# Second expert stage: block results written in block order and gathered per token, instead of scattered per block

**Trace summary.** One profiled execution on the slowest core, in us unless ns is written; L12 is line 12 of the kernel. 1 busy time (PEld: TensorE's weight loads), 2 busy tenths in 40 slices (PEclk: granted clock), 3 DMA queues, 4 the chain that ended last, 5 costly groups with the idle time before them and its releaser, 6 DMA issues. The chain is left out here.

```text
span 1178.4 us, 22592 instructions
## 1 busy us (share of the span) xinstructions
PE 1060.5 (90%) x8188; PEld 658.8 (56%) x8188; DVE 779.2 (66%) x2357; ACT 572.4 (49%) x1192; POOL 384.5 (33%) x499
## 2 busy tenths in 40 slices
PE   5789899978999899899998989899999999876998
PEld 3447644547765454456665545457777555543455
DVE  6843577567678654567887678572454777969755
ACT  3859435663425633374555266515443154547443
POOL 2445303000001210033666425437776033843000
PEclk9989999998989999999999899999999999977999
DMA  9100000000022030000000000526665400000001
GB/s 375 57 1 3 1 2 1 1 1 1 1 115 119 2 144 1 0 1 3 2 3 2 1 2 2 195 95 209 187 195 155 143 1 2 2 1 0 1 1 36
DMA packets 23485, 60.73 MB, mean 52 GB/s; under 512 B 3681, under 2 KB 12009, under 8 KB 22480
## 3 DMA queue, kind: packets, MB, share of 16 engines
q1 hardware_dynamic: 18864, 48.92, 11.8%
q0 software_dynamic: 4512, 10.37, 3.0%
HBM read 52.95 MB, written 8.29 MB: 52 GB/s over the span
## 5 line engine op out<-in xcount | busy, mean ns | idle before, releaser
L972 ACT ACTIVATE PT<-PS 128x384 f32<-128x384 f32 (+1 forms) x320 | 153.2, 530 | 160.5 <-PE PS L720 116.0
L871 DVE CUSTOM_DVE_ANT_0 junk<-PS,TRI 128x128 bf16<-128x128 f32 (+1 forms) x384 | 111.0, 352 | 2.3 <-PE PS L701 2.3
L701 PE MATMUL PS<-KS,QM 32*128 32x128 f32 (+1 forms) x768 | 90.2, 344 | 8.8 <-ACT PT L972 1.6
L270 PE MATMUL PS<-identb 128*128 128x512 bf16 x366 | 94.3, 396 | 3.7 <-PEq L480 1.1
L701 PEld LDWEIGHTS PS<-KS,QM 32*128 32x128 f32 x768 | 73.7, 184 | 41.2 <-issue 21.9
L720 PE MATMUL PS<-QM,KS 32*128 32x256 f32 (+1 forms) x768 | 88.7, 348 | 0.5 <-ACT PT L972 0.2
L1052 POOL TENSOR_TENSOR OD<-OD 128x256 f32<-128x256 f32 x16 | 11.6, 726 | 234.1 <-DVE OD L931 234.1
L1030 POOL TENSOR_SCALAR_AFFINE_SELECT PT<-PT 128x512 f32<-128x512 f32 x96 | 60.3, 634 | 70.1 <-ACT PT L972 70.1
L790 PE MATMUL PS<-PT,VM 128*32 128x256 f32 (+1 forms) x1024 | 72.7, 359 | 8.4 <-POOL PT L1030 7.8
L1301 POOL TENSOR_TENSOR ROT<-RC,RS 128x512 f32<-128x512 f32 x16 | 20.3, 1269 | 148.5 <-DVE RS L1290 145.8
L720 PEld LDWEIGHTS PS<-QM,KS 32*128 32x128 f32 x768 | 66.0, 184 | 3.3 <-issue 2.7
(11 more groups left out here) (392 smaller groups left out, 2648.4 us busy)
## 6 DMA issues: line engine op xcount, KB each, us to landing
WD<-w2d_in SPq DMA_DIRECT2D x47, 256.0 KB, 3.5
WU<-w2u_in SPq DMA_DIRECT2D x1, 5632.0 KB, 18.5
WA<-wl_in SPq DMA_DIRECT2D x1, 5137.0 KB, 15.1
GB<-gate_rows SPq DMA_DIRECT2D x8, 512.0 KB, 7.8
WU<-chosen SPq DMA_DIRECT2D x16, 256.0 KB, 5.8
WB<-wb_in SPq DMA_DIRECT2D x1, 3208.0 KB, 19.2
WA<-wa_in SPq DMA_DIRECT2D x1, 2560.0 KB, 15.1
WA<-w2s_in SPq DMA_DIRECT2D x6, 384.0 KB, 15.9
```

Source lines behind the costliest of these rows:

```text
L270: pe.matmul(PS[:, bank, :].rearrange("p (a n) -> p a n", a=4), identb[:], identb[:].rearrange("p (a n) -> p a n", a=1).to_broadcast([P, 4, ...
L701: return pe.matmul(PS[:, s, m * T:m * T + n], queries(U, v)[rows, m * P:(m + 1) * P], keys(U, v)[rows, 0:n], start=True, stop=True, skip_g ...
L871: last = dve.tensor_tensor_reduce(junk[:, s, m * P:m * T + P], PS[:, s, m * T:m * T + (m + 1) * P], TRI[:, (1 - m) * P:T], 1.0, NEG, ALU.a ...
L972: act.activation(PT[:, g % 3, st_slot(k), 0:W], PS[:, st_bank(g, k), 0:W], ACT.Exp, scale=scale).then_inc(S["at_exp"], 1)
```

**Old kernel.**

| | before |
|---|---|
| median of 3 runs | 1185.25 us (1182.38 to 1185.63) |
| the profiled execution | 1180.5 us |
| its span in the profile | 1178.4 us |
| granted TensorE clock, mean | 0.967 |
| PE busy | 1060.5 us (90%) |
| DVE busy | 779.2 us (66%) |
| POOL busy | 384.5 us (33%) |
| scatters to `chosen` | 47, mean 1022 ns on POOL |
| gathers of block inputs | 47, mean 984 ns on POOL |

**Computes.**

```python
def _L2_ffn_setup():
    B, S, H = (2, 256, 256)
    E, K = (16, 4)
    I_MOE, I_SH = (176, 704)
# per token (the same mathematics, in this kernel's terms):
# probs = softmax(x @ router); the K largest, normalised, are the gates
# out[token] = sum over k of gate[token, k] * down_e(silu(x @ gate_e) * (x @ up_e)),  e = expert k of token
#            + sigmoid(x @ sh_gate_w) * shared(x)
```

**Change tried.**

`chosen` gets a row for every slot of every block (47 x 128 rows), in block order. SyncE writes each block's YB there with a plain transfer of 128 rows of 1 KB as soon as VectorE has copied it, in a loop with the loads of the down weights. GpSimd no longer scatters; it issues the 47 input gathers one behind another, waits until all block writes have landed, and then issues an indirect gather for each token tile and each rank, which is TT * TOP2 = 32 of them, in the order of the tiles. They read by SLOT, the slot number of each (token, rank) pair, which was computed before too. The plain read-back is gone. `returned(g)` waits for the 8 gathers of its pair of tiles.

```diff
@@ build_decoder
-    chosen = nc.dram_tensor("chosen", [TOP2 * B * T, D], F32, kind="Internal").ap()
+    chosen = nc.dram_tensor("chosen", [NBLK * P, D], F32, kind="Internal").ap()
@@ experts2, sync
-                    for b in range(NBLK - RINGW):
-                        sp.wait_ge(S["down_ps"], d["down_ps"] + routed(b))
-                        weights(b + RINGW)
-                    for j in range(RINGE):
-                        sp.wait_ge(S[f"out_slot{j}"], d[f"out_slot{j}"] + 16 * len(range(j, NBLK, RINGE)))
-                    for g in range(TT // 2):
-                        for k in range(TOP2):
-                            at = k * B * T + 2 * g * P
-                            sp.dma_start(spare[k][:, 2 * g:2 * g + 2, :], chosen[at:at + 2 * P, :].rearrange("(t p) n -> p t n", p=P)
-                                         ).then_inc(S[f"rows{g}"], 16)
+                    for b in range(NBLK):
+                        if b + RINGW < NBLK:
+                            sp.wait_ge(S["down_ps"], d["down_ps"] + routed(b))
+                            weights(b + RINGW)
+                        sp.wait_ge(S["evacuated"], d["evacuated"] + b + 1)
+                        sp.dma_start(chosen[b * P:(b + 1) * P, :], YB[:, b % RINGE, :]).then_inc(S[f"out_slot{b % RINGE}"], 16)
@@ experts2, vector
-                        dve.wait_ge(S[f"rows{g}"], d[f"rows{g}"] + 16 * TOP2)
+                        dve.wait_ge(S[f"rows{g}"], d[f"rows{g}"] + 16 * 2 * TOP2)
@@ experts2, gpsimd
-                    for b in range(RINGX + AHEAD):
+                    for b in range(NBLK):
                         gather(b)
-                    for b in range(NBLK):
-                        if b + RINGX + AHEAD < NBLK:
-                            gather(b + RINGX + AHEAD)
-                        pool.wait_ge(S["evacuated"], d["evacuated"] + b + 1)
-                        pool.indirect_dma_start(chosen, bass.IndirectOffsetOnAxis(DEST[:, b:b + 1], 0), YB[:, b % RINGE, :], None,
-                                                bounds_check=SPARE_ROW - 1, oob_is_err=False).then_inc(S[f"out_slot{b % RINGE}"], 16)
+                    for j in range(RINGE):
+                        pool.wait_ge(S[f"out_slot{j}"], d[f"out_slot{j}"] + 16 * len(range(j, NBLK, RINGE)))
+                    pool.wait_ge(S["slots"], d["slots"] + 1)
+                    for t in range(TT):
+                        for k in range(TOP2):
+                            n = TOP2 * t + k
+                            pool.indirect_dma_start(spare[k][:, t, :], None, chosen, bass.IndirectOffsetOnAxis(SLOT[:, n:n + 1], 0)
+                                                    ).then_inc(S[f"rows{t // 2}"], 16)
```

More of the change, by code:

```diff
@@ L213, in build_decoder @@
              "part_first", "part_rest", "part_second", "part_third", "pr_first", "pr_rest", "pr_second", "pr_third",
-             "out_done"] + [f"w_slot{j}" for j in range(RING2)] + [f"out_slot{j}" for j in range(RINGE)] + [f"x_slot{j}" for j in range(RINGX)]
+             "out_done"] + [f"w_slot{j}" for j in range(RING2)] + [f"rows{j}" for j in range(TT // 2)] + [f"x_slot{j}" for j in range(RINGX)]
     S = {n: sem(n) for n in names}
@@ L222, in build_decoder @@
     for j in range(RINGE):
-        OVER[f"rows{j}"] = (("x_in0", "x_in1", "ident_in", "const_in")[j], 16)
+        OVER[f"out_slot{j}"] = (("x_in0", "x_in1", "ident_in", "const_in")[j], 16)
     for j in range(RINGW):
```

**Outcome.** Change in run time: +1.9%.

| | before | after |
|---|---|---|
| median, 8 runs each | 1185.44 us (1181.47 to 1186.38) | 1205.7 us (1204.3 to 1210.71) |
| ratio to before | | 1.0189, 95% interval 1.0168 to 1.021 |
| the profiled execution | 1180.5 us | 1205.82 us |
| its span in the profile | 1178.4 us | 1203.7 us |
| granted TensorE clock, mean | 0.967 | 0.959 |

The kernel is slower, by 1.7 to 2.1%. On 1185.44 us the ratio is 22.4 us, with an interval from 19.9 to 24.9 us. The two medians differ by 20.3 us and the two profiled spans by 25.3 us; the profiled execution of before, 1180.5 us, was faster than any of the eight runs in the table.

What follows compares the result with a forecast made beforehand. It took TensorE to bound the blocks and the 32 gathers to lengthen the path at the end. Sum: 1185.3 + 22.3 (later adds) + 1.0 (clock) - 0.5 (blocks) = 1208.1 us; predicted 1208 us, range 1201 to 1214.

Steps and rivals of the forecast that it cites:

- the later end of VectorE's last adds: End of the expert stage: the last eight adds wait for the last gather, ending at 961.0 instead of 938.7 us, 22.3 us later.
- TensorE's clock: After the blocks: TensorE runs out of shared work during the gathers; a lower clock after its pause may add 1.0 us.
- The blocks gain nothing: Expert blocks: TensorE sets the pace, so freeing POOL and VectorE's 6.1 us of waits gains at most 1 us; sum takes 0.5.
- The gathers' pitch: Fetch at the stage's end: two gathers in a row start 1.26 us apart, so 32 take about 40 us.
- When the first gather starts: After the last block's copy at 912.4 us, its write takes 2.6 us to land, so gathers start at 915.0 us.
- From the last gather to the adds: End of the fetch: the last gather starts at 954.1 us and lands some 3.3 us later, at 957.4 us.
- All that follows shifts: Behind the adds in VectorE's order: last shared product, final sums and next layer's normalisation shift by the same 22.3 us.
- a way to a faster kernel: Blocks and final fetch: scatter waits of 6.1 us on the path, gathers hidden behind shared chunks; 1179.2 us, chance of faster 0.02.

**Why the prediction was right.**

The main cause is the number of indirect gathers at the end of the expert stage. POOL puts 32 of them out one behind another, 1.26 us apart, after the last block has been written, and VectorE's adds of the fetched rows, behind which the rest of the layer stands, wait for them. With 16 gathers instead of 32 (the adds of the other two ranks then took what stood in their buffers) the kernel took 1188.42 us and its ratio to the kernel before was 1.0025 (interval 1.0008 to 1.0043), against 1.0189 (1.0168 to 1.021) with 32. With no gathers at all, block results still written in block order but read back by 16 plain transfers, it was 0.9992 (0.9971 to 1.0013).

The prediction was 1208 us, range 1201 to 1214; measured were 1205.7 us and a ratio that gives 1207.8 us on the median before. The prediction added 22.3 us for the later end of VectorE's last adds, 1.0 us for TensorE's clock and took 0.5 us off for the blocks, 22.8 us in all; the measured ratio is 22.4 us (19.9 to 24.9 us). Point by point:

- **The blocks gain nothing.** The prediction said that TensorE sets the pace there and that POOL's free time and the 6.1 us in which VectorE waited for scatters are worth at most 1 us. With the block-order writes and the plain read-back, thus without scatters and without gathers at the end, the kernel took 1184.14 us, ratio 0.9992 (0.9971 to 1.0013), and from the first to the last block's input TensorE took 111.3 us as before. The 0.5 us that stood in the sum for it was not seen.
- **The gathers' pitch.** This is the time from the start of one gather to the start of the next. It was read from two input gathers in a row in the trace of before, 1.26 us. Measured: 1.258 us over 31 steps. Halving the bytes of each gather left it at 1.263 us and the time at 1208.9 us, so this pitch goes with the gather and not with its bytes; POOL is busy for 0.94 to 0.95 us of it either way.
- **When the first gather starts.** The prediction took 2.6 us from the end of VectorE's last copy of a block's result to the first gather, without a row for it; it was 916.76 - 914.22 = 2.54 us.
- **From the last gather to the adds.** The prediction took 3.3 us and called it an estimate from the first input gather of the blocks to TensorE's use of it. That row doesn't give it: the gather starts at 787.71 us and TensorE's first turning at 793.9 us, 6.2 us later, and TensorE was at other products in between, so it shows no landing. The trace after has 958.49 - 955.75 = 2.74 us. The term was 0.6 us too long, and its size rested on no row. The Trainium skill, in DMA: Bandwidth & Descriptors, section Anatomy of one DMA — SWDGE (gpsimd) path, gives a DMA about 2.0 us and its bytes at 436 GB/s, by which 128 KB would be an estimated 2.3 us; the trace has 2.7 us from the start of the gather's instruction to the adds.
- **All that follows shifts.** The prediction said that the last shared product, the final sums and the next layer stand behind the adds in VectorE's order, and shift with them. They do: the stretch from the last copy to the end of the adds grew by 21.6 us, predicted 22.3 us.
- **TensorE's clock.** The prediction allowed a microsecond; the two traces show 1.84 us, with the mean granted clock down to 0.61 between 945 and 960 us. With dummy products in TensorE's pauses the clock stayed at 1.00 and those 1.8 us were gone from the trace, while the kernel still took 1207.08 us. That is the term whose size was most wrong, by 0.8 us.

That the sum comes so close is in part luck. The 0.7 us too much up to the end of the adds stand against 0.8 us too little for the clock and 0.5 us for a gain in the blocks that did not come; the traces, without the part that arises before the changed stage, give 23.4 us against the 22.8 us of the sum, and the times resolve no difference of that size.

The prediction also named a way to a faster kernel, 1179.2 us. It needed the 6.1 us in which VectorE waited for scatters to be on the path, and the gathers to go out much closer together than those of the blocks. Neither was so: the first fell with the ratio of 0.9992 without scatters, the second with the pitch of 1.258 us.

In the kernel before, the rows also had to be moved by index, by 47 scatters of about the same price each on POOL (1022 ns on average, against 949 ns for the median gather at the end). But these were put out during the blocks, where TensorE was busy without a break (25.00 of 25 us from 825 to 850 us) and did not wait for POOL. The change makes POOL put out 15 indirect transfers fewer in all, 79 instead of 94, but puts 32 of them where they can't be hidden: from the last copy to the end of the last adds the kernel before took 26.3 us, and the path through the gathers is 2.5 us until the first, 39.0 us from the first to the last, 2.7 us until its rows are used and 3.6 us of adds: 47.9 us in all, which is 21.6 us more.

**What to carry to other kernels.**

Count indirect transfers by number and place, not by bytes: here each had a price on GpSimd, 1.26 us, that halving its bytes (128 rows of 512 B instead of 1 KB) did not lower, and two consecutive ones in the trace of before gave the pitch for the sum. A gather with another number of rows was not tried. The 47 scatters spread over a loop that TensorE bounds were free (ratio 0.9992 without them), while 32 gathers collected behind the loop stood on the path (1.0189); ask first what else there is to do in the stretch that they are moved to. Freeing GpSimd, which was not the bound, gained nothing here, though VectorE's 6.1 us of waits for it could be read in the trace.

**What was not expected of the hardware.**

A gather on POOL took 0.94 to 0.95 us as a rule. With 32 gathers of whole rows three took 1.00 us, and each of these had started 0.1 to 0.2 us before VectorE's shared product behind a group of adds (931.81, 941.87 and 951.93 us against 931.90, 941.97 and 952.14 us). With 16 gathers two took 1.19 us, in the middle of VectorE's adds. The cause is open. In the kernel that keeps the scatters and adds the gathers, the first gather started 919.39 - 916.43 = 3.0 us after the start of the last scatter, whereas in the changed kernel the last plain write by SyncE, queued at 914.3 us, let it start 916.76 - 914.3 = 2.5 us later.
